# A graph-network stack on one core: the attention written out as one chain, with the second layer's keys kept in SBUF

**Profiler page.** One profiled execution on the slowest core, in us unless ns is written; L12 is line 12 of the kernel. 1 busy time (PEld: TensorE's weight loads), 2 busy tenths in 40 slices (PEclk: granted clock), 3 DMA queues, 4 the chain that ended last, 5 costly groups with the idle time before them and its releaser, 6 DMA issues. The chain is left out here.

```text
span 2500.7 us, 35849 instructions
## 1 busy us (share of the span) xinstructions
PE 2366.2 (95%) x12704; PEld 1941.9 (78%) x12704; DVE 2097.4 (84%) x2829; ACT 1571.3 (63%) x1839; POOL 335.4 (13%) x322
## 2 busy tenths in 40 slices
PE   8999899999999999999999699999999599999997
PEld 3454788777788888888888579888888488888886
DVE  6575899999988888888898788888887689999995
ACT  5565677666677767677677465665665365555554
POOL 0000010335200000000043311111111301111111
PEclk9999999999999999999999899999999799999999
DMA  9867699999999989999999634444443444444440
GB/s 378 306 248 289 261 353 354 349 352 355 362 379 380 363 332 342 343 376 382 363 343 345 254 111 150 138 142 143 142 143 104 161 137 144 143 143 143 143 126 14
DMA packets 111507, 627.32 MB, mean 251 GB/s; under 512 B 12832, under 2 KB 15392, under 8 KB 54048
## 3 DMA queue, kind: packets, MB, share of 16 engines
q1 hardware_dynamic: 104304, 610.31, 67.4%
q0 software_dynamic: 4992, 14.69, 1.7%
q10 hardware_dynamic: 2096, 0.79, 0.1%
HBM read 615.25 MB, written 10.49 MB: 250 GB/s over the span
## 5 line engine op out<-in xcount | busy, mean ns | idle before, releaser
L583 DVE TENSOR_TENSOR low_ring<-raw_ring,high_ring 128x2048 fp32r<-128x2048 f32 x384 | 874.5, 2290 | 123.7 <-ACT high_ring L993 119.5
L993 ACT ACTIVATE high_ring<-raw_ring 128x2048 fp32r<-128x2048 f32 x384 | 735.4, 1916 | 258.2 <-PE psum L433 249.0
L431 PE MATMUL psum<-high_ring,xs 128*128 128x512 f32 x1536 | 609.4, 397 | 20.1 <-DVE low_ring L583 20.1
L433 PE MATMUL psum<-high_ring,xs 128*128 128x512 f32 x1536 | 600.4, 391 | 0.0
L432 PE MATMUL psum<-low_ring,xs 128*128 128x512 f32 x1536 | 600.3, 391 | 0.0
L1115 ACT ACTIVATE pt_h<-psum 128x512 fp32r<-128x512 f32 x512 | 295.2, 597 | 350.2 <-PE psum L540 341.6
L498 PE MATMUL psum<-pt_h,xs 128*128 128x256 f32 x2048 | 423.2, 290 | 5.4 <-DVE pt_l L921 4.9
L921 DVE TENSOR_TENSOR pt_l<-psum,pt_h 128x512 fp32r<-128x512 f32 x512 | 341.6, 688 | 97.4 <-ACT pt_h L1115 95.2
L431 PEld LDWEIGHTS psum<-high_ring,xs 128*128 128x128 f32 x1536 | 289.4, 188 | 88.8 <-DVE low_ring L583 21.0
L498 PEld LDWEIGHTS psum<-pt_h,xs 128*128 128x128 f32 x2048 | 334.5, 190 | 21.2 <-DVE pt_l L921 17.5
L433 PEld LDWEIGHTS psum<-high_ring,xs 128*128 128x128 f32 x1536 | 289.1, 188 | 61.1
(11 more groups left out here) (128 smaller groups left out, 2021.9 us busy)
## 6 DMA issues: line engine op xcount, KB each, us to landing
raw_ring<-in_adj_t_dram SPq DMA_DIRECT2D x384, 1024.0 KB, 5.1
ring<-in_adj_dram SPq DMA_DIRECT2D x256, 512.0 KB, 3.6
ring<-in_adj_dram SPq DMA_DIRECT2D x32, 2048.0 KB, 8.5
x_d<-ys POOLq DMA_DIRECT2D x16, 256.0 KB, 5.9
xr<-x_d POOLq DMA_DIRECT2D x8, 256.0 KB, 7.1
h_d<-hy POOLq DMA_DIRECT2D x16, 128.0 KB, 2.6
hk_d<-hk POOLq DMA_DIRECT2D x16, 128.0 KB, 3.4
xt<-hk_d SPq DMA_DIRECT2D x4, 512.0 KB, 5.7
```

Source lines behind the costliest of these rows:

```text
L431: nc.tensor.matmul(o, x_high, high[:, j, :], start=(u == 0), stop=False)
L433: last = nc.tensor.matmul(o, x_low, high[:, j, :], start=False, stop=(u == NT - 1))
L583: nc.vector.tensor_tensor(flat(low_tile(T)), raw_tile(T), flat(high_tile(T)).bitcast(fp32), ALU.subtract).then_inc(low_made, 1)
L993: nc.scalar.activation(flat(high_tile(T)), raw_tile(T), ACT.Copy).then_inc(high_made, 1)
```

**Starting point.**

| | before |
|---|---|
| time, median of three | 2497.74 us |
| profiled execution, its own time | 2502.37 us |
| its span in the trace | 2500.7 us |
| TensorE busy | 2366.2 us (95%) |
| VectorE busy | 2097.4 us (84%) |
| ScalarE busy | 1571.3 us (63%) |
| GpSimd busy | 335.4 us (13%) |
| chain that ended last | PE 25%, DVE 8%, issue 4%, DMA 2% |

**Task.**

```python
x = layernorm(x + L0(x, adj));  x = layernorm(x + L1(x, adj));  x = layernorm(x + L2(x, adj))

def _agnn(x, a, beta):
    x_norm = x / clip(norm(x, axis=-1, keepdims=True), 1e-12, None)
    scores = beta[0] * (x_norm @ x_norm.T)
    scores = where(a > 0, scores, -1e9)
    attn = softmax(scores, axis=-1)
    return attn @ x

h = leaky(_agnn(x, adj, beta1))      # leaky: h if h > 0 else 0.3 * h
h = leaky(_agnn(h, adj, beta2))
x = layernorm(x + h)
```

**Modification.** The loops of the attention become straight code, one chain of 64 tiles over both layers. The keys of layer 1 go from PSUM into an SBUF tile `kt`; space for it comes from `pt_h` and `pt_l`, in which the second tile of a pair now has half the key tiles, used twice. The keys are split into high and low in eight parts instead of four. Three quarters of the scores of a layer's first two tiles are made ahead of it: for layer 0 in the end of the last pass, for layer 1 in steps 32 and 33 of layer 0. The values of layer 1 are loaded into ring slot 3, all but the last two tiles of them ahead of the rest, and their low parts are made on VectorE instead of GpSimd. The scaling by the row sum and the squares for the norm go from VectorE to ScalarE, the clamp of the squares to GpSimd. The PSUM banks of the passes' `rows` and `columns` move from 2 and 3 to 6 and 7.

```diff
--- before.py
+++ after.py
-        pt_h = sb("pt_h", [P, NT, PT2], fp32r)
-        pt_l = sb("pt_l", [P, NT, PT2], fp32r)
+
+        RO = NT // 2
+        pt_h = sb("pt_h", [P, NT + RO, P], fp32r)
+        pt_l = sb("pt_l", [P, NT + RO, P], fp32r)
+
+        kt = sb("kt", [P, N])
...
         hz = sb("hz", [P, 2, D])
-        hk = sb("hk", [P, PT2])
...
-        xn = res
+        xn = ring[:, 3, :].rearrange("p (t d) -> p t d", d=D)
...
-                def tile_rows(g, tt):
-                    for q in range(4):
-
-                        wait_apart(sp, tp_done, g * 32 + (8 * NT * layer + 8 * tt + 2 * q + 2))
-                        cut = slice(q * 2 * CH, (q + 1) * 2 * CH)
-                        sp.dma_start(ring[:, tt, cut], adj[bass.ds(g * 4 * P + tt * P, P), cut])\
-                          .then_inc(a_loaded[tt][q], 16)
-
-                tile_rows(0, 0)
-                tile_rows(0, 1)
-                if layer == 1:
-
-                    sp.wait_ge(pv_done, NT // 2)
-                    sp.wait_ge(hk_stored, 16 * (NT // 2))
-                    for part in range(4):
-                        cut = slice(part * (N // 4), (part + 1) * (N // 4))
-                        sp.dma_start(xt[:, cut], hk_d[:, cut]).then_inc(hk_loaded[part], 16)
+            def tile_rows(r):
+                for q in range(4):
+
+                    sp.wait_ge(tp_done, 8 * r + 2 * q + 2)
+                    part = slice(q * 2 * CH, (q + 1) * 2 * CH)
+                    node = r % NT * P
+                    sp.dma_start(ring[:, r % FR, part], adj[node:node + P, part]).then_inc(a_loaded[r % FR][q], 16)
+
+            for r in range(2 * NT):
+                if r == NT + 3:
+
+                    sp.wait_ge(tp_done, 8 * r + 8)
+                    h_rows = h_d.rearrange("(t p) d -> p t d", p=P)
+                    sp.wait_ge(h_stored, 16 * (NT // 2 - 1))
+                    sp.dma_start(xn[:, 0:NT - 2, :], h_rows[:, 0:NT - 2, :]).then_inc(hv_loaded[0], 16)
                     sp.wait_ge(h_stored, 16 * (NT // 2))
-                    sp.dma_start(xn[:, :, :], h_d.rearrange("(t p) d -> p t d", p=P)).then_inc(hv_loaded, 16)
-                tile_rows(0, 2)
-                tile_rows(0, 3)
-                with sp.Fori(1, NT // 4) as g:
-                    for tt in range(4):
-                        tile_rows(g, tt)
+                    sp.dma_start(xn[:, NT - 2:NT, :], h_rows[:, NT - 2:NT, :]).then_inc(hv_loaded[1], 16)
+                    sp.wait_ge(v_split, 3)
+                tile_rows(r)
...
+            def scores(layer, t, q):
+                n = place(layer, t, q)
+                pe.wait_ge(ql_ready, NT * layer + t + 1)
+                pe.wait_ge(k_split, KU * layer + 2 * q + 2)
+
+                pe.wait_ge(s_masked, n + 1)
+                for weights, parts in ((q_h, (k_h, k_l)), (q_l, (k_h,))):
+                    for c in range(2):
+                        j = (2 * q + c) * CH
+                        for part in parts:
+                            last = nc.tensor.matmul(psum[:, 2 * (n % 2) + c, :], weights[:, t % 2, :],
+                                                    part[:, j:j + CH],
+                                                    start=(weights is q_h and part is k_h),
+                                                    stop=(weights is q_l), skip_group_check=True)
+                last.then_inc(s_ready, 1)
...
+            def product(layer, T, block):
+                second = T - 2 if T % 2 else T - 3
+                if layer == 1 and second == 1 and block == 0:
+                    pe.wait_ge(v_split, 3)
+                pe.wait_ge(ev_low, 8 * (NT * layer + second) + block + 1 + 2)
+                o = psum[:, 6, 0:PT2].rearrange("p (t i) -> p t i", i=P)
+                for u in range(4 * block, 4 * block + 4):
+                    for v, probs in ((v_h, pt_h), (v_h, pt_l), (v_l, pt_h)):
+                        last = nc.tensor.matmul(o, v[:, u, :], pt_pair(probs, u),
+                                                start=(u == 0 and v is v_h and probs is pt_h),
+                                                stop=(u == NT - 1 and v is v_l))
+                if block == 7:
+                    last.then_inc(pv_done, 1)
...
+            def step(layer, T):
+                back = 2 <= T < NT + 2
+                for w in range(8):
+                    if T < NT and w % 2 == 0:
+                        scores(layer, T, w // 2)
+                    if 3 <= T < NT + 3 and w in BLOCKS[T % 2]:
+                        product(layer, T, BLOCKS[T % 2][w])
+                    if back:
+                        probs_columns(layer, T - 2, w)
+                    if T >= 5 and T % 2 and w == 1:
+                        sums_rows(layer, T)
+                    if layer == 0 and T in (NT, NT + 1) and w in (3, 5, 7):
+
+                        scores(1, T - NT, (w - 3) // 2)
+                if layer == 0 and normed(T) is not None:
+                    normed_columns(normed(T))
+
             rows(CHUNKS - 1)
             columns(CHUNKS - 2)
+            scores(0, 0, 0)
+            scores(0, 0, 1)
             columns(CHUNKS - 1)
-
+            scores(0, 0, 2)
+            for q in range(3):
+                scores(0, 1, q)
             for layer in range(2):
-                R0 = NT * layer
-                G0 = NT // 2 * layer
-
-
-
-                BLOCKS = ({1: 4, 3: 5, 5: 6, 7: 7}, {2: 0, 4: 1, 6: 2, 7: 3})
-
-                def product(block):
-
-                    for u in range(4 * block, 4 * block + 4):
-                        for v, probs in ((v_h, pt_h), (v_h, pt_l), (v_l, pt_h)):
-                            last = nc.tensor.matmul(psum[:, 6, 0:PT2], v[:, u, :], probs[:, u, :],
-                                                    start=(u == 0 and v is v_h and probs is pt_h),
-                                                    stop=(u == NT - 1 and v is v_l))
-                    if block == 7:
-                        last.then_inc(pv_done, 1)
-
-                def step(g, tt, scores, back, ends):
-                    if scores:
-                        pe.wait_ge(ql_ready, g * 4 + (R0 + tt + 1))
-                    for q in range(4):
-                        if isinstance(g, int) and g * 4 + tt == 0:
-
-                            pe.wait_ge(k_split, 4 * layer + q + 1)
-                        if scores:
-
-                            pe.wait_ge(s_masked, g * 16 + (4 * (R0 + tt) + q + 1))
-                            slot = tt % 2
-                            for weights, parts in ((q_h, (k_h, k_l)), (q_l, (k_h,))):
-                                for c in range(2):
-                                    j = (2 * q + c) * CH
-                                    for part in parts:
-                                        last = nc.tensor.matmul(psum[:, 2 * (q % 2) + c, :], weights[:, slot, :],
-                                                                part[:, j:j + CH],
-                                                                start=(weights is q_h and part is k_h),
-                                                                stop=(weights is q_l), skip_group_check=True)
-                            last.then_inc(s_ready, 1)
-                        if back and q == 0:
-                            pe.wait_ge(exp_done, g * 16 + 4 * (R0 + tt - 1))
-                        for w in (2 * q, 2 * q + 1):
-                            if w in BLOCKS[tt % 2] and (ends if tt % 2 == 0 else back):
-                                block = BLOCKS[tt % 2][w]
-                                if block == 0 and isinstance(g, int) and g == 0 and layer == 1:
-                                    pe.wait_ge(v_split, 2)
-
-                                tile_2 = R0 + tt - (2 if tt % 2 else 3)
-                                pe.wait_ge(ev_low, g * 32 + (8 * tile_2 + block + 1 + 2))
-                                product(block)
-                            if back:
-
-                                pe.wait_ge(ev_low, g * 32 + (8 * (R0 + tt - 2) + w + 1))
-                                for i in range(4):
-                                    u = 4 * w + i
-                                    last = nc.tensor.transpose(psum[:, 4 + w % 2, i * P:(i + 1) * P],
-                                                               ring[:, (tt - 2) % 4, u * P:(u + 1) * P], ident[:, :])
-                                last.then_inc(tp_done, 1)
-                            if ends and tt % 2 and w == 1:
-
-
-                                G = g * 2 + (tt // 2 - 2)
-                                pe.wait_ge(o_staged, G + (G0 + 1))
-                                if layer == 0:
-                                    pe.wait_ge(hk_ready, G + 1)
-                                else:
-                                    pe.wait_ge(h_ready, G + G0)
-                                for t in range(2):
-                                    last = nc.tensor.transpose(psum[:, 7, t * P:(t + 1) * P],
```

(326 more changed lines are left out.)

269 lines of the change are left out of this document (67 added, 202 removed).

**Outcome.** Faster: a run takes 2.4% less time than it did.

The kernel after takes 2437.99 us (median of four runs, 2437.32 to 2440.16) against 2497.59 us before: 59.6 us less, a ratio of 0.9756 with a 95% interval of 0.9745 to 0.9768. The forecast was 2426 us with 2396 to 2456.

What follows compares the result with a forecast made beforehand. The prediction took TensorE to set the attention's pace, closely followed by VectorE, whose results it awaits in order. Savings of 14 (start) + 33 (turn) + 25 (steady steps) = 72 us gave 2426 us, 8 times in 10 between 2396 and 2456 us.

Steps and rivals of the forecast that it cites:

- The steady steps: Attention loop: about 1 us per tile, some 60 us over 64 tiles, is coupling; 25 us of it would be saved.
- VectorE gives work to ScalarE: Steady steps, layer 0: VectorE loses about half a microsecond of work per tile to ScalarE, an estimate.
- The key store blocks GpSimd's next query: Steady steps: the store no longer blocks the query, which waited 29.6 us in 300 us; only part reached TensorE.
- The loop's bookkeeping: Steady steps: the loop's bookkeeping goes, part of the 25 us, with no size of its own.
- The turn: Between the layers: no key load, most value load hidden, six of eight first score quarters in the drain; 33 us saved.
- what must remain: At the turn: the last pair's finish, its key part and the first exponentials stay; no separate size given.
- The start: Attention's start, 25.06 us of TensorE work in 40 us: earlier, smaller key splits and six early quarters save 14 us.
- The feared other side: Product blocks 0.4 us slower from straight code or split probability reading: 102 us cost, about 2528 us; slower by over 0.2%: 0.07.

**Why the prediction was right on the whole, and where its terms were off.**

**The main cause.** The kernel became 59.6 us faster (2497.6 to 2438.0 us, ratio 0.9756, 0.9745 to 0.9768) because TensorE lost its waits inside the two layers and more than half of its idle time between them. In the traces, whose spans differ by 65.2 us, layer 1 from its first to its last product went from 477.6 to 458.1 us, layer 0's own work from 479.2 to 464.7 us (read with the early scores, the six quarters for layer 1 that are now made in its last steps, taken out of it), and the turn between the layers from 63.0 to 36.1 us (TensorE's idle time there from 29.8 to 13.4 us), of which 3.9 us are paid back in layer 0's last steps. So about 34 us come from the steady steps, 23 from the turn, 6.7 from the start and 1.5 from the end. The experiments show the causes of the steady part, and of the turn in part; the start is read from the traces alone.

**The steady steps: 25 us forecast, about 34 measured, and for other reasons.** The forecast put the gap between a tile's time and TensorE's own work on it at 1 us, 60 us over 64 tiles, and took 25 of the 60. Both numbers were off, in opposite directions. The gap was smaller. Its 15.8 us a tile holds for layer 0, but layer 1 ran at 15.7 us, TensorE's own work, with the small transposes that the forecast left out, is 15.0 and not 14.8 us (a pair of tiles now takes 29.9 to 30.0 us), and not all tiles of a layer run at this rhythm. And the change closed the gap whole: TensorE is busy for 300 of 300 us. Of the three causes that the forecast named:

- *VectorE gives work to ScalarE.* The amount was right, 9.3 us of VectorE's work in 300 us or half a microsecond a tile (269.7 against 260.4 us, layer 0), but the move as such is worth little. It concerns the finish of each pair, where VectorE sums, scales and normalises the pair's result: with scaling and squares back on VectorE, and the finish still in two pieces, the kernel took 2440.5 us. With the finish back in one piece it took 2452.3 us, and layer 1 471.2 instead of 458.1 us. What paid is that the low parts of two transpose groups now pass between the two pieces; TensorE waits for these low parts, not for VectorE's total.
- *The key store blocks GpSimd's next query.* It did, and ScalarE behind it for 2.7 us a pair, but with the store alone put back the kernel took 2440.2 us, no different from after. With both the store and the whole finish back it took 2466.2 us, 11 us more than the two single costs add up to, and layer 0 484.3 us. Layer 0's loss was a collision: ScalarE's copies of the transposed probabilities come late and VectorE's finish is long, in the same odd step. Against these 484.3 us, layer 0 took 471.9 us without the store and 469.8 us without the whole finish, so taking away either brings 12 to 15 of the 16 us that taking away both brings.
- *The loop's bookkeeping.* Writing out the loops of the kernel before, without the extra semaphore increments beside their waits, gave 2490.2 us, 8 us of gain, all that is clear of it in layer 1 (477.6 to 469.4 us). Layer 0 stayed at 479.1 us: there the store and the finish set the pace. In layer 1 the loops' 8.2 us and the whole finish's 13.1 us account for the 19.5 us gained.

**The turn: 33 us forecast, 23 net.** The mechanism was right. With layer 1's six early score quarters made after layer 0 the kernel took 2444.6 us; with its values loaded only after the last store 2448.6 us, the turn 47.0 instead of 36.1 us long. Each was undone alone, so the two costs need not add up, and what the keys kept in SBUF gave by themselves was not tried. The mis-sized term is what must remain, which the forecast took to be the last pair's finish, its key part and the first exponentials. The early scores were counted as saved, and cost TensorE 3.9 us in layer 0's last steps. Of the 36.1 us that are left, TensorE is idle for 13.4: 4.9 us behind the last pair's finish, 3.6 for the last keys, 3.0 for the low part of the third tile's query, which comes behind the first exponentials, and 2 for the low parts of the first probabilities. And its granted clock is 0.81 there: the first group of scores took 2.91 us, against 1.39 us at the full clock. The forecast had no term for the query or for this clock; how much each lengthens the turn no run isolates.

One thing that looks like a cost is none. The values now lie in a slot of the adjacency's ring, so the fourth tile's row is loaded only when they are split, and the chain of waits holds 4.11 us of that load. But VectorE, which masks that row, was busy with other work until 0.29 us before (first the chain, then VectorE's timeline, with its idle time in brackets):

```profile
1948.41 4.11 DMA ring<-in_adj_dram
...
1952.54 0.69 DVE L817 TENSOR_SCALAR ring<-ring 128x1024 f32<-128x1024 f32 x1 [0.29 <-DMA ring<-in_adj_dram]
```

**The start: 14 us forecast, 6.7 measured.** This step failed by the size of its term. The forecast read TensorE's 25.06 busy us of 40 as a hole to fill. But VectorE was busy for 31.77 of the same 40 us, with masks, maxima and the keys' low parts that the change only reorders; it had 8.2 us idle to give, and after the change it is busy for 36.17. What left the chain of waits is the last store of the passes, behind which the kernel before began to split its keys:

```profile
1421.49 6.15 DMA x_d<-ys
```

After, VectorE's own work fills that place. No run isolates the start; this is read from the two traces, and kernels with the same code for the start differ there by up to 4 us between traces.

**The feared other side did not come.** The product blocks read the two tiles' probabilities as two runs of 128 columns and took no longer: 283 ns in the median before and after. Straight code did not starve TensorE in the steady stretches. The Trainium skill (Runtime: NRT & Kernel Launch, section Instruction fetch mechanics) says that straight code is streamed ahead while branches can stall the fetch. The trace agrees with the first half, as TensorE was busy for 300 of 300 us in straight code; a branch's stall by itself no run here shows.

**Why the time was still within the range.** The terms were 7 and 10 us too large at the edges and 9 us too small in the middle, and 1.5 us at the end had not been forecast: 72 us became the 65.2 us by which the traces differ. The medians differ by 59.6 us, since the profiled execution of before was 4.8 us above its median. That the errors have opposite signs is luck.

**What to carry to other kernels.**

Put a side task of an in-order engine in pieces between the results that the bottleneck waits for; here, in layer 1, that was worth 10 us and moving part of it to another engine 3. Two delays that fall in the same step can each look free when taken out or put back alone, so test the pair before dismissing one. Before counting a whole hole of the bottleneck at an edge, read how busy the other engines are in the same window; here VectorE's 8.2 idle us were a better guide than TensorE's 15, though no run tested it. And time by a repeated event, first to last, rather than by a count in a window.

**What the runs showed that had not been expected.**

Loops written out helped one layer by 8.2 us and the other by 0.1 us, with the same code in both but for the finish and the stores. And an in-order queue made a transfer critical that nothing on the path needed: the values' load, 10 us later, moved the scores by 10.5 us (3.62 to 14.15 us of waiting), because in ScalarE's queue the values' high parts stand ahead of the last keys: ScalarE waited 11.9 us for the load.
